# A graph convolution and mixture of experts kernel: token transposes, beta's additions and the layer norm's scaling placed elsewhere

### What does this kernel compute?

```python
def block(x):                       # x: (16, 256, 16, 16) = batch, nodes, F, T
    h = graph_conv(group_norm(x))   # temporal attention, spatial attention,
    x = x + h                       # Chebyshev graph products, conv over T, residual
    t = tokens(group_norm(x))       # 4096 tokens of 256
    return x + from_tokens(moe(t))  # 8 experts, top 2

def graph_conv(x):
    E = softmax(V_e @ sigmoid(prod + b_e))          # temporal, per image 16 x 16
    S = softmax(V_s @ sigmoid(prod2 + b_s))         # spatial, per image 256 x 256
    sg = relu(sum_k (cheb[k] * S) x Theta[k])
    y = relu(conv_T(sg) + tb + x @ rw + rb)
    return (y - mean_T(y)) / sqrt(var_T(y) + 1e-5) * gamma + beta

def moe(t):
    p = softmax(t @ gate_w.T)                       # top 2 of 8, renormalised
    return sum over the 2 chosen e of p_e * ((gelu(t @ w1[e].T) * (t @ w3[e].T)) @ w2[e].T)
```

### What does the change do?

TensorE transposes and gates the tokens of an image at the start of the next turn, behind the next logits, and transposes the gate's logits after the first quarter of the graph products. ScalarE copies them at the start of that turn, and its normalisation for them goes to the end of its turn. Beta is added by group in 32 additions of half the size: those of the first group between the second group's normalisations, those of the second group around its tanh and exp. VectorE's maximum of the gate logits is woven into the chain of the choice, and its scaling of the centred y stands after all other chains, ahead of the slots.

```diff
@@ tensor: turn
                 if ahead1:
                     logits(i + 1, 1 - q)
+                if back3:
+                    tokens(i - 3, 1 - q)
                 if now:
                     graph(i, q, 0, 0)
+                if back3:
+                    turn_logits(i - 3, 1 - q)
+                if now:
                     graph(i, q, 0, 1)
...
                 if back3:
                     prefix(i - 3, 1 - q)
-                if back2:
-                    tokens(i - 2, q)
-                if back2:
-                    turn_logits(i - 2, q)
@@ scalar: first stage
                     if j >= 2:
                         copy_x(g, j - 2)
+                    if g and j < GB:
+                        add_beta(0, 2 * j, 2 * j + 2)
...
-            x_all = xs[:].rearrange("p b c (o t) -> p (b c) o t", t=T)
+            x_all = xs[:].rearrange("p (g b) c (o t) -> p g (b c) o t", g=GROUPS, t=T)
-            def add_beta(first, end):
-                act.wait_ge(a_xnv, B)
-                act.wait_ge(a_xna, B)
+            def add_beta(g, first, end):
+                act.wait_ge(a_xnv, GB * (g + 1))
+                act.wait_ge(a_xna, GB * (g + 1))
                 for t in range(first, end):
-                    nc.scalar.activation(x_all[:, :, :, t], x_all[:, :, :, t], ACT.Identity,
+                    nc.scalar.activation(x_all[:, g, :, :, t], x_all[:, g, :, :, t], ACT.Identity,
                                          bias=sm("beta")[:, t:t + 1], scale=1.0).then_inc(x_beta, 1)
...
-            add_beta(0, T // 2)
+            add_beta(1, 0, 7)
             temporal_tanh(1)
-            add_beta(T // 2, 3 * T // 4)
+            add_beta(1, 7, 8)
             temporal_exp(1)
-            add_beta(3 * T // 4, T)
+            add_beta(1, 8, T)
@@ scalar: turn
+                if back3:
+                    copy_tokens(i - 3, 1 - q)
                 if back1:
                     square(i - 1, 1 - q)
...
                 if ahead1:
                     copy_features(i + 1, 1 - q, 0)
-                if back2:
-                    normalise(i - 2, q)
                 if ahead2:
                     tanh(i + 2, q)
                 if ahead1:
                     copy_features(i + 1, 1 - q, 1)
                 if back2:
-                    copy_tokens(i - 2, q)
+                    normalise(i - 2, q)
@@ gpsimd
-            pool.wait_ge(x_beta, T)
+            pool.wait_ge(x_beta, GROUPS * T)
@@ vector: turn
                         yield from ln_roots(i - 1, 1 - q)
+
+                def scaled():
+                    if back1:
                         yield from ln_c(i - 1, 1 - q)
...
-                choice = router(route_b)
+                def choose():
+                    yield from router(route_a)
+                    yield from router(route_b)
+
+                choice = choose()
                 weave(centre())
-                weave(router(route_a), statistics())
+                weave(statistics())
                 variance = layer_norm()
                 weave(attention(), along=(variance, choice))
                 weave(variance, group_norm(), matrices(), choice)
+                weave(scaled())
                 weave(router(route_c))
```

### What did one profiled run look like?

How to read it: one execution, slowest core, us unless ns; L and a number is a source line. 1 busy time by engine, 2 the same in 40 slices (tenths; PEclk the granted TensorE clock), 3 DMA queues, 4 the chain that set the end, 5 groups by cost and what they waited for, 6 DMA issues and landing times.

```text
span 685.8 us, 11952 instructions
## 1 busy us (share of the span) xinstructions
PE 538.0 (78%) x2664; PEld 363.6 (53%) x2665; DVE 395.7 (58%) x1697; ACT 253.8 (37%) x619; POOL 198.6 (29%) x267
## 2 busy tenths in 40 slices
PE   0557279989999999999983309999999999999243
PEld 0223147767776677676762204666666666665122
DVE  4745123788888888888899652333333333332265
ACT  0435833443444444444432201333333333333232
POOL 5000000113333333333334430434433433434000
PEclk9989558999999999999996557999999999999555
DMA  9900000000000000000010141222222222221697
GB/s 304 423 7 2 0 1 0 1 1 25 32 34 30 32 32 32 32 34 30 32 39 32 39 132 55 85 78 88 84 83 87 84 84 90 84 84 35 206 298 231
DMA packets 36260, 52.86 MB, mean 77 GB/s; under 512 B 4605, under 2 KB 31360, under 8 KB 35968
## 3 DMA queue, kind: packets, MB, share of 16 engines
q1 hardware_dynamic: 24816, 30.86, 14.3%
q0 software_dynamic: 6480, 16.85, 6.6%
q10 hardware_dynamic: 4928, 4.72, 2.1%
HBM read 30.19 MB, written 23.14 MB: 78 GB/s over the span
## 4 chain that ended last, share of the span: by engine, by line
PE 47%; DVE 31%; DMA 8%; issue 7%; ACT 4%; SPq 1%; POOL 1%; DVEq 0%; POOLq 0%; ACTq 0%
PE bank L614 18%; PE bank L629 9%; DMA xT<-yrows 5%; DVE vq L1012 4%; PE bank L492 4%; PE bank L601 2%; PE bank L622 2%; DVE vq L1011 2%; PE bank L377 2%; DVE work L1173 2%; PE bank L459 2%; DVE work L1189 2%; ACT xs L714 2%; DVE work L1224 1%; PE bank L367 1%
## 5 line engine op out<-in xcount | busy, mean ns | idle before, releaser
L614 PE MATMUL bank<-w,xT 128*128 x284 | 137.5, 607 | 2.0 <-DVE xT L1413 2.0
L1413 DVE COPY xT<-bank 128x256 f32<-128x256 f32 x71 | 30.2, 425 | 145.8 <-PE bank L601 145.8
L978 POOL DMA_INDIRECT yrows<-xT,dest x71 | 69.6, 980 | 141.1 <-ACT xT L834 137.0
L492 PE MATMUL bank<-work 128*128 128x256 f32 x384 | 95.0, 391 | 0.0
L946 POOL DMA_INDIRECT xrows<-xtok,slot x64 | 67.2, 1050 | 92.2 <-DVEq L1310 75.1
L492 PEld LDWEIGHTS bank<-work 128*128 128x128 f32 x384 | 71.9, 194 | 9.6 <-issue 0.8
L629 PE MATMUL bank<-w,xT 128*128 x284 | 73.3, 380 | 1.6 <-ACT xT L839 1.6
L935 POOL TENSOR_TENSOR yg<-work,sml 128x512 f32<-128x512 f32 x16 | 17.9, 1121 | 191.2 <-DVE work L1224 191.2
L614 PEld LDWEIGHTS bank<-w,xT 128*128 128x128 f32 x284 | 49.4, 194 | 38.1 <-issue 38.1
L828 ACT ACTIVATE xT<-bank 128x256 f32<-128x256 f32 x71 | 27.3, 384 | 97.4 <-PE bank L614 97.4
L629 PEld LDWEIGHTS bank<-w,xT 128*128 128x128 f32 x284 | 48.5, 190 | 6.2 <-issue 2.6
(11 more groups left out here) (200 smaller groups left out, 993.2 us busy)
## 6 DMA issues: line engine op xcount, KB each, us to landing
xT<-xrows SPq DMA_DIRECT2D x71, 129.0 KB
xT<-yrows SPq DMA_DIRECT2D x32, 256.0 KB, 3.9
xs<-x_in SPq DMA_DIRECT2D x4, 1024.0 KB, 10.2
w<-w13t_in SPq DMA_DIRECT2D x1, 4096.0 KB, 18.4
out<-xT ACTq DMA_DIRECT2D x16, 256.0 KB, 4.1
w<-w2t_in SPq DMA_DIRECT2D x1, 2048.0 KB, 22.8
yrows<-xT,dest POOLq DMA_INDIRECT x71, 2.4
xrows<-xtok,slot POOLq DMA_INDIRECT x64
```

What stands on the lines that cost most here:

```text
L492: last = mm(bank[6][:, h * N:(h + 1) * N], z[:, p, c, k, h], A[:, p, c, k], start=(c == 0 and k == 0), stop=(c == C - 1 and k == K - 1))
L614: last = mm(bank[2 + q][:, :], xc[:, q, c], w13[:, e, c].rearrange("p w n -> p (w n)"), start=(c == 0), stop=(c == C - 1))
L978: pool.indirect_dma_start(yrows, bass.IndirectOffsetOnAxis(ap=dest[:, q], axis=0), yo[:, q], None, bounds_check=2 * TOKENS - 1, oob_is_err ...
L1413: V.tensor_copy(xc[:, q].rearrange("p c k -> p (c k)"), bank[q][:, 0:C * P]).then_inc(c_xc, 1)
```

### What were the times without the change?

| what | value |
|---|---|
| time, median of 3 runs | 689.44 us (686.73 to 690.37) |
| profiled execution | 687.6 us, span 685.8 us |
| VectorE busy in the turns, 200 to 260 us | 53.53 of 60 us |
| TensorE / ScalarE / GpSimd busy there | 55.40 / 26.59 / 24.26 us |
| one turn, from the start of L1189 (250.87 us) to the next (267.93 us) | 17.06 us |
| L935 and L937, GpSimd's two operations in a turn | 1.13 and 1.27 us |
| granted TensorE clock, 80 to 100 us and 200 to 260 us | 0.59 and 1.00 |

### What was expected?

The prediction took VectorE to bound the turns, with slack on TensorE and ScalarE. From 689.4 us it took 5 for the turns and 1.5 for the first stage, and added 1.5 at the end: about 684.5 us, range 676 to 697.

### Did it help?

New time over old: 1.0087, so slower.

The changed kernel took 694.70 us (median of 10 runs, 690.61 to 697.42) against 688.42 us for the kernel before (10 runs, 686.07 to 690.37): a ratio of 1.0087, 95% interval 1.0063 to 1.0111. It is slower by about 6 us, where 684.5 us was forecast. The profiled execution has a span of 690.6 us against 685.8.

What follows compares the result with a forecast made beforehand.

Steps and rivals of the forecast that it cites:

- the stalls in the slot computation: End of VectorE's turn: the stall under GpSimd's multiplication moves along with the scaling, costing about 0.75 us in place of 1.0.
- the wait for TensorE ahead of the slots: VectorE's wait before the slots: moving gate and token work behind the next logits frees its 0.37 us each turn.
- the strongest way to the other side: GpSimd's second operation also stalls the slot computation: 1.2 us a turn, about 700 us; slower by over 0.5% had chance 0.23.
- 0.4 us wait of the bias addition: Middle of the turn, some 1.7 us shorter: the bias addition would wait about 0.4 us for TensorE's product.
- What the tokens are worth: In each turn, moved gate and token work frees 0.37 us before the slots and about 0.2 before the router's maximum.
- Beta's size: First stage: halved, spread beta additions cut holds by about 6 us and add about 4.5 us delay, net 1.5 less.
- The holds of the second tanh and exp: First stage: beta additions of 1.14 us hold both operations; halving the additions cuts these holds, about 6 us.
- 16 half additions between the normalisations: First stage: about 9.1 us of ScalarE between the second group's normalisations, delaying the first tanh and exp about 4.5 us.
- what follows: End of the kernel: last image's tokens go one turn later and its group norm awaits the late scaling, 1.5 us more.

### Why was the prediction wrong?

The forecast was 684.5 us, and 694.70 us was measured, against 688.42 us before. A turn of the pipeline was to become 0.4 us shorter and became 0.52 us longer (17.58 us against 17.06). Two steps failed, both on the moved scaling: the price of the stalls in the slot computation, where GpSimd's second operation was left out, and the wait for TensorE ahead of the slots.

- **The main cause: the moved scaling puts both of GpSimd's operations into the slot computation, behind a wait for TensorE.** GpSimd's multiplication and addition (1.12 and 1.27 us) start behind VectorE's scaling. Before, in the middle of the turn, they held two small VectorE operations for 0.98 and 0.21 us; the addition ran mostly beside VectorE's products from PSUM. At the end of the turn they hold two others for 0.34 and 0.93 us, the second a 128x16 addition of two SBUF tensors that takes 1.10 us instead of 0.17. So the stalls were not reduced, and what the middle of the turn gained besides is lost to the scaling itself and a longer wait. With the scaling alone moved, the old kernel took 703.48 us against 689.47; with the scaling alone put back, the changed kernel took 679.06 us. With the scaling left late and only GpSimd's addition held until the slots were done, the changed kernel took 675.35 us, and the old kernel with the late scaling fell from 703.48 to 684.83 us. So the late scaling loses by the addition's stall: without that stall it is slightly better than the old place (684.83 against 688.35 us), though it still costs the longer wait.

- **The first step that failed: the stalls.** The prediction put the stalls in the slot computation at 0.75 us in place of 1.0, since some operations there read PSUM and would pass. Those did pass, at 0.14 to 0.17 us. But there were two stalls, 0.34 us under the multiplication and 0.93 us under the addition: 1.27 us, against 0.98 + 0.21 = 1.19 us before. That the second operation might stall was named as the strongest way to the other side, priced at 1.2 us a turn and 700 us in all; it cost 0.93 us a turn. It deserved to be the main case: two operations of 1.1 and 1.3 us back to back can hardly pass unseen through a chain of dependent SBUF operations, and only 1.66 us of such a chain lay ahead of the next turn.

- **The second step that failed: the wait ahead of the slots was to be saved and doubled instead.** The prediction took VectorE as the bound and TensorE as having slack, and counted 0.37 us gained; yet TensorE was busy for 55.40 of 60 us. The wait is 0.73 us now, behind the scaling. VectorE comes to its last group norm operation 1.72 us earlier in its turn, but TensorE's prefix sums stand behind the convolution and the second half of the features, and these came only 0.76 us earlier (14.32 us into the turn instead of 15.08). With the scaling late the wait is 0.73 us both with and without the token work, and with the scaling back it is 0.38 us: the late scaling lengthens it, and the token work did not shorten it. The expected 0.4 us wait of the bias addition of the spatial attention, on the other hand, is under 0.1 us in a normal turn (the product ends at 247.27 us, the addition starts at 247.30).

- **These errors partly cancel.** With the addition's stall taken away the turn is 16.66 us, 0.40 us shorter than before, just what was forecast for the turn. That is luck: the remaining stall is 0.34 us and not 0.75, the stalls of before were 1.19 us and not 1.0, and the bias addition does not wait, while the wait for TensorE is 0.36 us longer and not 0.37 us shorter.

- **Half-clock turns were not foreseen.** At 17.58 us a turn, two turns of the changed kernel lasted 19.18 and 21.03 us, together 5.05 us above the others; the old kernel with the late scaling had turns of 17.84 us and three of 19.43 to 21.39 us, 8.6 us above. In the five kernels with turns of 16.66 to 17.06 us (the one before among them) the granted clock was 1.00 from 140 to 320 us. With GpSimd's addition held, the trace shows neither the stall nor the slow turns; ten full turns at 0.92 us are about 9 us of the 19.35 us that came back, and the slow turns 5 us. The rest was not separated, nor was which gap on TensorE tips the clock. That the clock has just two levels and that TensorE's own recent activity sets it is what the Trainium skill says, "TensorE: Matmul & The Clock Gate", section "What's actually happening". The levels agree: the same matmuls took 0.92 us at 1.00 and 1.65 us as the clock fell to 0.50. On the activity the traces here do not decide: equal gaps on TensorE (busy for 2.20 of 4 us) stood ahead of a fall and in a turn without one.

- **What the tokens are worth came out near the forecast by luck.** They and the longer chain of the choice were to save 0.57 us a turn, some 7 us. With beta spread alone the kernel took 687.39 us, and with the token work and the choice moved as well 679.06 us: 8.3 us less. But the turn was only 0.19 us shorter than before (16.87 against 17.06 us). In the traces that kernel is 9.3 us ahead of the one before: 2.9 us by the start of the first turn with convolution results, 1.6 us in one early turn (17.59 instead of 19.17 us), 2.7 us in all others, and 2.1 us behind them. Tokens and choice were not separated.

- **Beta's size came out, its account did not.** 1.5 us were forecast as gained and 2.1 us measured (687.39 against 689.47 us; 0.1 to 0.5%). The holds of the second tanh and exp, about 6 us, did go. But with 16 half additions between the normalisations, counted at 4.5 us of delay, the input of the tanh came 6.6 us later (8.2 less the 1.6 us of the later start). A pair of half additions takes 1.32 us or more, where 1.14 was counted, and TensorE's granted clock from 50 to 60 us was 0.67 against 0.97; the two were not separated. The chain to the exp is as long as before, 32.29 against 32.33 us, so the 2 us are not explained by it.

- **The medians side by side.** 689.47 us before, less 2.1 for beta, less 8.3 for the tokens and the choice, plus 15.6 for the scaling, is 694.7 us; each term is the distance between two runs, so the sum holds by construction. In the old kernel the late scaling cost 14.0 us.

In the profile the loss is smaller, 4.8 us: the 11 turns from 182 us on took 193.8 us instead of 185.0, what lies ahead of them ended 0.8 us earlier, and what follows took 3.2 us less, where 1.5 us more was forecast, in part since the experts' first matmuls at half clock were fewer (one group of four at 3.77 us instead of two).

### What carries over to other kernels?

When an operation is moved, follow what it releases on the other engines to where that will now run, and lay each released operation beside its new neighbours. Look also at what the next wait of the moved chain is for: time gained ahead of a wait for another engine is lost in it, here 0.36 us a turn. In this kernel GpSimd's operations on SBUF did little harm beside VectorE operations that read PSUM or reduce, and much beside a chain of small ones with two SBUF inputs, of which one was held for 0.93 us; one extra wait on GpSimd was worth 19 us. A stall of this kind shows as busy time, so look for small operations whose median is far above their minimum (the held addition: 0.168 us at least, 1.102 in the median of 16).

### What did the runs show of the hardware?

- A VectorE operation on two SBUF tensors that started inside a GpSimd tensor_tensor lasted until that one ended, at either size seen: 1.10 us for 128x16 elements, 1.12 us for 128x2, against 0.17 and 0.16 us otherwise. A tensor_scalar from SBUF to SBUF on 128x2 elements was held as well (0.51 us instead of 0.17). A reciprocal, reductions and additions with one input in PSUM were not (0.17 us for the reciprocal, 0.69 us for a reduction of 128x512, 0.16 us for a small addition with an input in PSUM).
- This agrees with the Trainium skill, "SBUF — State Buffer", section "Who interferes with whom": VectorE's second read goes through a port pair that it shares with GpSimd under an exclusive lock, taken for a whole instruction, and an instruction with at most one SBUF input outside the two-port modes stays clear of it.
- A turn that is 0.5 us longer can cost more than that: beside the 0.52 us in each of ten full turns (5.2 us), the trace of the changed kernel has two spells at half clock that cost as much again (5.05 us). Spells at half clock in the full turns stood only in the two kernels whose turn was 17.58 or 17.84 us; that the longer turn brings them is likely and not shown.
